# Queries and keys projected already turned, in three float32r terms, and the causal mask added within the row maximum

### What does this kernel compute?

```python
h = _layernorm(x) * (1 + ca) + sa
q = (h @ wq).reshape(B, T, H, Dh)
kv_up = ((h @ w_down) @ w_up).reshape(B, T, H, 2 * Dh)
k, v = (kv_up[..., :Dh], kv_up[..., Dh:])
q, k = _apply_rope(q, 0), _apply_rope(k, 0)        # pairs (x1, x2) -> (x1 cos - x2 sin, x1 sin + x2 cos)
scores = einsum('bqhd,bkhd->bhqk', q, k) * Dh ** -0.5
scores = where(causal, scores, -inf)
attn = softmax(scores, axis=-1)
out = einsum('bhqk,bkhd->bqhd', attn, v).reshape(B, T, H * Dh)
x = x + ga * (out @ wo)
# then: a routed feed-forward (64 experts), a second layer with attention and 8 experts
```

### What does the change do?

Queries and keys are now projected transposed, 512 tokens at a time, with the head dimension on the partitions, in four units per head (queries and keys of each half of the tokens); weights and inputs are split into a float32r high and low part, and three products stand for the float32 one. The scale of the scores moves into the query weights. The rotation works on 512 columns, with the two halves of the head dimension read across partitions, and nothing is transposed afterwards. A unit of the next head is projected in every odd step; its first two rotary products follow at the end of that step, the third at the end of the next, even one. GpSimd adds in the even step and splits in the odd one. The mask matmul is gone: one VectorE instruction adds a mask to all score columns, writes them back negated, and takes the row minimum; the exponential then has the scale -1. To make room in SBUF, the rotary buffers and the transposed probabilities lie in `hT`, `ckvT` and `wv_t`, whose contents are no longer needed by then, and the second layer's modulation row has a tensor of its own, allocated later.

```diff
-        w_q = [sb(f"w_q{b}", [P, KD, DH]) for b in range(2)]
-        w_k = [sb(f"w_k{b}", [P, DH]) for b in range(2)]
+        w_qk = sb("w_qk", [P, KD + 1, DH])
+        w_hi = [sb(f"w_hi{b}", [P, KD + 1, DH], F32R) for b in range(2)]
+        w_lo = [sb(f"w_lo{b}", [P, KD + 1, DH], F32R) for b in range(2)]
+        hT_hi, hT_lo = sb("hT_hi", [P, KD, T], F32R), sb("hT_lo", [P, KD, T], F32R)
+        ckvT_hi, ckvT_lo = sb("ckvT_hi", [P, T], F32R), sb("ckvT_lo", [P, T], F32R)
...
+        rope_a = [hT[:, 0, b * 512:(b + 1) * 512] for b in range(2)]
+        rope_b = [hT[:, 1, b * 512:(b + 1) * 512] for b in range(2)]
+        rope_r = [ckvT[:, b * 512:(b + 1) * 512] for b in range(2)]
+        probsT = [wv_t[:, b * NT:(b + 1) * NT, :] for b in range(2)]
...
+        def unit(h, i, u):
+
+            if i < 0:
+                h, i, u = h - 1, i + NT, 1 - u
+            return h + 1, 1 - u, i // 2, 4 * (h + 1) + i // 2
...
+        def half(j):
+            return slice(j // 2 * 512, (j // 2 + 1) * 512)
...
             def _(pe):
-                def project(h, i, u, n):
+                def project(h, u, j, n):
 
                     wait_pos(pe, ab_done, n)
-
-                    pe.wait_ge(w_ready[u], 16 * h + 32 - 16 * u)
-                    for k in range(KD):
-                        pe.matmul(pj_ps[:, 0:DH], hT[:, k, i * P:(i + 1) * P], w_q[u][:, k, :],
-                                  start=(k == 0), stop=(k == KD - 1))
-                    pe.matmul(pj_ps[:, DH:2 * DH], ckvT[:, i * P:(i + 1) * P], w_k[u][:],
-                              start=False, stop=True, skip_group_check=True).then_inc(proj_done, 1)
...
+                    if j == 0:
+                        pe.wait_ge(w_split, h + 1)
+                    parts = [(k, hT_hi[:, k, half(j)], hT_lo[:, k, half(j)]) for k in range(KD)]
+                    if j % 2:
+                        parts = [(KD, ckvT_hi[:, half(j)], ckvT_lo[:, half(j)])]
+                    for m, (k, x_h, x_l) in enumerate(parts):
+                        pe.matmul(pj_ps[:], w_hi[u][:, k, :], x_h, start=(m == 0), stop=False)
+                        pe.matmul(pj_ps[:], w_lo[u][:, k, :], x_h, start=False, stop=False)
+                        mm = pe.matmul(pj_ps[:], w_hi[u][:, k, :], x_l, start=False, stop=(m == len(parts) - 1))
+                    mm.then_inc(proj_done, 1)
...
-                        mm = pe.matmul(s_ps[i % 2][:, bank, d0 - lo:d0 - lo + P], ident_b[:], mask_b[:],
-                                       start=False, stop=True, skip_group_check=True)
                         mm.then_inc(s_ready, 1)
+                    if i % 2:
+                        hn, un, j, n = unit(h, i, u)
+                        if coming(hn):
+                            project(hn, un, j, n)
...
             def _(dve):
-                def rope_products(i, n, b):
+                def rope_first(j, n):
 
                     dve.wait_ge(proj_done, n + 1)
                     wait_pos(dve, rope_done, n - 1)
...
+                    dve.tensor_tensor(rope_a[j % 2], pj_ps[:], rope[:, 0, half(j)], ALU.mult)
+                    dve.tensor_tensor(rope_b[j % 2][0:P // 2], pj_ps[P // 2:P, :], rope[P // 2:P, 1, half(j)], ALU.mult)
+
+                def rope_second(j):
+                    dve.tensor_tensor(rope_b[j % 2][P // 2:P], pj_ps[0:P // 2, :], rope[0:P // 2, 1, half(j)], ALU.mult).then_inc(ab_done, 1)
...
-                        dve.tensor_reduce(nmax[:, i % 4:i % 4 + 1], scores_view(i % 2, i)[0], mybir.AxisListType.XY, ALU.max,
-                                          negate=True).then_inc(max_done, 1)
+                        dve.sem_inc(dve_steps, 1)
+                        view, parts = scores_view(i % 2, i)
+                        mask = mask_w[:, T - (i + 1) * P:T].rearrange("p (a c) -> p a c", a=len(parts))
+                        dve.tensor_tensor_reduce(view, view, mask, -1.0, 3e38, ALU.add, ALU.min,
+                                                 nmax[:, i % 4:i % 4 + 1]).then_inc(max_done, 1)
...
+                    if i % 2 == 0:
+                        hn, un, j, n = unit(h, i - 1, u)
+                        if coming(hn):
+                            rope_second(j)
+                    if i == 0 and coming(h + 1):
+                        split_weights(h + 1, 1 - u)
+                    if i % 2 == 1:
+                        hn, un, j, n = unit(h, i, u)
+                        if coming(hn):
+                            rope_first(j, n)
...
             def _(act):
+                def high_qk(u, j, n):
+                    act.wait_ge(rope_done, n + 1)
+                    act.activation(qk_hi[u][:, j % 2, half(j)], rope_r[j % 2], ACT.Copy).then_inc(qk_hi_done, 1)
...
                 def step(h, i, u):
                     g = h * NT + i
...
+                    if i % 2:
+                        hn, un, j, n = unit(h, i - 2, u)
+                        if coming(hn):
+                            high_qk(un, j, n)
+                    if i == 0 and coming(h + 1):
+                        high_weights(h + 1, 1 - u)
...
             def _(pool):
+                def rope_sum(j, n):
 
                     pool.wait_ge(ab_done, n + 1)
+                    pool.tensor_tensor(rope_r[j % 2], rope_a[j % 2], rope_b[j % 2], ALU.add).then_inc(rope_done, 1)
+
+                def split_qk(u, j, n):
+
+                    pool.wait_ge(qk_hi_done, n + 1)
+                    pool.tensor_tensor(qk_lo[u][:, j % 2, half(j)], rope_r[j % 2], qk_hi[u][:, j % 2, half(j)], ALU.subtract).then_inc(qk_split, 1)
```

More of the change, by code:

```diff
@@ L113, in _ @@
                     dve.wait_ge(mod_ready, n + 1)
-                    dve.tensor_copy(modv[:, 0, n * 512:(n + 1) * 512], ps[n][:]).then_inc(mod_copied, 1)
+                    dve.tensor_copy(modv[0][:, n * 512:(n + 1) * 512], ps[n][:]).then_inc(mod_copied, 1)
                 dve.wait_ge(mod_copied, 3)
-                finish_modulation(dve, modv[:, 0].rearrange("p (a b d) -> p a b d", a=2, b=3), gneg, gsign, gate_step)
+                finish_modulation(dve, modv[0][:].rearrange("p (a b d) -> p a b d", a=2, b=3), gneg, gsign, gate_step)
 class NormSems:
@@ L291, in _, with attention0 @@
                     act.activation(ckv[:, 4 * c:4 * c + 4, :], ps[2 + c][:].rearrange("p (n l) -> p n l", n=4), ACT.Copy).then_inc(ckv_copied, 1)
-def attention0(nc, src, hT, ckvT, ckv, outT, wv_t, wo, late_loaded, rope, rope_loaded, ident, ident_b, mask_b):
+def attention0(nc, src, hT, ckvT, ckv, outT, wv_t, wo, late_loaded, rope, rope_loaded, ident, mask_w):
     with ExitStack() as ctx:
@@ L309, in ps @@
             return ctx.enter_context(nc.psum_tensor(name, [P, 512], F32))
-        w_q = [sb(f"w_q{b}", [P, KD, DH]) for b in range(2)]
-        w_k = [sb(f"w_k{b}", [P, DH]) for b in range(2)]
+        w_qk = sb("w_qk", [P, KD + 1, DH])
[3 more added lines that the diff above has]
+        ckvT_hi, ckvT_lo = sb("ckvT_hi", [P, T], F32R), sb("ckvT_lo", [P, T], F32R)
         qk_hi = [sb(f"qk_hi{b}", [P, 2, T], F32R) for b in range(2)]
         qk_lo = [sb(f"qk_lo{b}", [P, 2, T], F32R) for b in range(2)]
[L315 to L320, removed]
+        probs = [sb(f"probs{b}", [P, (5 + b) * P]) for b in range(4)]
+        rope_a = [hT[:, 0, b * 512:(b + 1) * 512] for b in range(2)]
+        rope_b = [hT[:, 1, b * 512:(b + 1) * 512] for b in range(2)]
+        rope_r = [ckvT[:, b * 512:(b + 1) * 512] for b in range(2)]
+        probsT = [wv_t[:, b * NT:(b + 1) * NT, :] for b in range(2)]
         nmax, rowsum, rinv = sb("nmax", [P, 4]), sb("rowsum", [P, 4]), sb("rinv", [P, 4])
@@ L329, in sem @@
             return sems[-1]
-        w_ready = [sem("w_ready0"), sem("w_ready1")]
-        proj_done, ab_done, rope_done, qk_turned, qk_copied, qk_split = (
-            sem(n) for n in ("proj_done", "ab_done", "rope_done", "qk_turned", "qk_copied", "qk_split"))
+        w_ready = sem("w_ready")
+        x_hi, x_lo, x_lo1, w_hi_done, w_split = (sem(n) for n in ("x_hi", "x_lo", "x_lo1", "w_hi_done", "w_split"))
+        proj_done, ab_done, rope_done, qk_hi_done, qk_split = (
+            sem(n) for n in ("proj_done", "ab_done", "rope_done", "qk_hi_done", "qk_split"))
         s_ready, max_done, exp_done, recip_done, norm_done = (
@@ L337, in attention0 @@
         t_copied = [sem("t_copied0"), sem("t_copied1")]
-        pv_done, o_copied, pool_steps = sem("pv_done"), sem("o_copied"), sem("pool_steps")
+        pv_done, o_copied, pool_steps, dve_steps = sem("pv_done"), sem("o_copied"), sem("pool_steps"), sem("dve_steps")
         wov_ready, wov_copied = sem("wov_ready"), sem("wov_copied")
@@ L373, in real, with coming @@
             return not isinstance(h, int) or 0 <= h < H
+        def unit(h, i, u):
+            if i < 0:
+                h, i, u = h - 1, i + NT, 1 - u
+            return h + 1, 1 - u, i // 2, 4 * (h + 1) + i // 2
+        def coming(h):
+            return not isinstance(h, int) or 1 <= h < H
+        def half(j):
```

(142 more changed lines are left out.)

### Where does the old version spend its time?

One profiled execution on the slowest core, in us unless ns is written; L12 is line 12 of the kernel. 1 busy time (PEld: TensorE's weight loads), 2 busy tenths in 40 slices (PEclk: granted clock), 3 DMA queues, 4 the chain that ended last, 5 costly groups with the idle time before them and its releaser, 6 DMA issues. The chain is left out here.

```text
span 947.6 us, 18360 instructions
## 1 busy us (share of the span) xinstructions
PE 841.4 (89%) x6080; PEld 721.6 (76%) x6080; DVE 547.0 (58%) x1418; ACT 393.0 (41%) x906; POOL 372.8 (39%) x480
## 2 busy tenths in 40 slices
PE   4899999999999999999998954899378895999996
PEld 1489999999999999999888942566237684788886
DVE  4356666666665666666546537775763765454444
ACT  1275555555555656555562222222162313322221
POOL 0076566666656666666510001121210222334431
PEclk9799999999999999999999966899669795899998
DMA  7000000000000000000000082686200100111101
GB/s 299 18 9 10 10 9 8 0 8 8 8 8 8 8 0 8 8 8 0 1 1 1 1 287 70 184 283 208 87 0 1 62 1 1 53 59 47 50 25 44
DMA packets 23144, 45.07 MB, mean 48 GB/s; under 512 B 4288, under 2 KB 15936, under 8 KB 22464
## 3 DMA queue, kind: packets, MB, share of 16 engines
q1 hardware_dynamic: 22336, 42.45, 13.9%
q0 software_dynamic: 768, 2.10, 0.9%
HBM read 42.44 MB, written 2.10 MB: 47 GB/s over the span
## 5 line engine op out<-in xcount | busy, mean ns | idle before, releaser
L571 POOL TENSOR_TENSOR rope_r<-rope_a,rope_b 128x256 f32<-128x256 f32 x128 | 93.3, 729 | 194.5 <-DVE rope_b L489 161.2
L455 PE MATMUL o_ps<-probsT,ckv 128*128 128x128 f32 x1152 | 151.9, 277 | 1.9 <-DVE outT L517 0.5
L455 PEld LDWEIGHTS o_ps<-probsT,ckv 128*128 128x128 f32 x1152 | 138.6, 192 | 5.5 <-issue 4.7
L505 DVE TENSOR_REDUCE nmax<-s_ps 128x1 f32<-128x128 f32 (+7 forms) x128 | 96.5, 754 | 44.7 <-PE s_ps L433 44.5
L588 POOL TENSOR_SCALAR probs<-probs,rinv 128x128 f32<-128x128 f32 (+7 forms) x128 | 95.4, 745 | 10.5 <-DVE rinv L501 10.4
L554 ACT ACTIVATE probs<-s_ps,nmax 128x128 f32<-128x128 f32 (+7 forms) x128 | 94.7, 740 | 10.7 <-DVE nmax L505 6.7
L547 ACT ACTIVATE probsT<-t_ps 128x512 f32<-128x512 f32 (+3 forms) x128 | 66.2, 518 | 76.8 <-PE t_ps L443 75.7
L577 POOL TENSOR_TENSOR qk_lo<-turned,qk_hi 128x256 fp32r<-128x256 f32 x128 | 93.4, 730 | 4.7 <-ACT turned L534 4.7
L533 ACT ACTIVATE qk_hi<-o_ps 128x256 fp32r<-128x256 f32 x128 | 49.2, 385 | 92.3 <-PE o_ps L410 90.3
L443 PE MATMUL t_ps<-ident,probs 128*128 128x128 f32 x576 | 84.7, 274 | 0.2 <-POOL probs L588 0.2
L399 PE MATMUL pj_ps<-w_q,hT 128*128 128x128 f32 x512 | 79.4, 278 | 3.8 <-DMA w_k<-in_w_k 3.5
(11 more groups left out here) (267 smaller groups left out, 1928.1 us busy)
## 6 DMA issues: line engine op xcount, KB each, us to landing
e_up<-in_w_up SPq DMA_DIRECT2D x16, 768.0 KB, 5.1
e_dn<-in_w_dn SPq DMA_DIRECT2D x16, 384.0 KB, 6.4
wu<-in_w_up SPq DMA_DIRECT2D x14, 320.0 KB, 3.0
wo<-in_wo_p SPq DMA_DIRECT2D x1, 2048.0 KB, 10.3
w_q<-in_wq_split SPq DMA_DIRECT2D x16, 128.0 KB, 2.1
wd<-in_w_dn SPq DMA_DIRECT2D x14, 128.0 KB, 2.1
wmod<-in_L_wmod SPq DMA_DIRECT2D x1, 1536.0 KB, 6.3
wmod<-in_wmod_p SPq DMA_DIRECT2D x1, 1536.0 KB, 6.6
```

The costliest lines, as they stand in the source:

```text
L455: mm = pe.matmul(o_ps[:, 0:P], ckv[:, kb, :], probsT[tv % 2][:, kb, :], start=(kb == 0), stop=(kb == tv))
L505: dve.tensor_reduce(nmax[:, i % 4:i % 4 + 1], scores_view(i % 2, i)[0], mybir.AxisListType.XY, ALU.max, negate=True).then_inc(max_done, 1)
L571: pool.tensor_tensor(rope_r[r][:], rope_a[b][:], rope_b[b][:], ALU.add).then_inc(rope_done, 1)
```

### What were the times without the change?

| what | value |
|---|---|
| time, median of 3 runs | 949.34 us (949.18 to 950.0) |
| profiled execution: time, span | 949.69 us, 947.6 us |
| busy over the span: PE, DVE, ACT, POOL | 841.4, 547.0, 393.0, 372.8 us |
| mean granted TensorE clock | 0.927 of full speed |
| `s_ps` matmuls of L431 (three terms), x192 each | mean 398, 342 and 341 ns |
| `qk_lo` split on POOL, 128x256, x128 | mean 730 ns |

### What happened to the run time?

Slower: a run takes 2.7% more time than it did.

The changed kernel takes 974.64 us (970.76 to 979.06, 4 runs) against 949.44 us for the kernel before beside it: 1.0273 times as long, 95% interval 1.024 to 1.0306. The forecast was 926 us, faster.

A forecast was written before the change was run, and what follows sets the result against it. The prediction took TensorE as the head loop's limit, busy for 377.55 of 380 us. From 949 us it took 43 us of TensorE's saving and added 20 us of stalls: 926 us, range 905 to 946.

The forecast's parts named there:

- TensorE's saving: Head loop: TensorE saves 2.7 to 3.1 us a head, about 40 to 46 us over 15 heads.
- the 0.87 us: Each of a head's eight tiles: TensorE time of the float32 projection and two transposes taken out, 0.87 us.
- 1.3 us of stalls per head: Head loop: part of TensorE's saving comes back as stalls, 1.3 us per head, 20 us in all.
- a ring: Head loop, last rotation to next last rotation: about 6 us by estimate, as long as TensorE's two tiles.
- the start taken as even: Start of the kernel, where head 0 is split and projected: taken as even, no change in time.
- The way to "slower": Head loop: masked maximum at half the reduction's pace, 6 us more VectorE work per head, about 962 us; chance 0.11.

### Why was the prediction wrong?

**The main cause.** In every head TensorE stops ahead of the projections and waits for VectorE, which works off its queue in order. Ahead of a head's first projection it waits 2.6 us for the low part of the weights, which the change makes only one step earlier, behind a rotary product; ahead of the other three it waits about 1.5 us a head in all (19.3 us over the 13 heads of 380 us) for the third rotary product, which frees the only projection bank. With the weights split half a head earlier and the third product moved next to the first two, these waits were gone and the kernel took 900.19 us, 5.3% less than before (interval 5.0% to 5.6%), with all the arithmetic of the change in it. So the loss of 2.7% lies in where the change put VectorE's work, not in the work.

**Nearly right: TensorE's saving.** The forecast took the old projection and transposes out (0.87 us a tile), 18 float32r terms of 0.24 us a head in, and the mask's matmul out: 2.7 to 3.1 us a head, and a kernel near 905 us if nothing else waited. With both waits removed the kernel took 900, and the distance from one head's widest maximum to the next's, 27.4 us before, was 23.6: a saving of 3.8 us. Part of the difference is the 0.87 us, read at one tile: over 100 to 480 us that work took 0.90 us in the mean, and up to 1.05.

**Wrong: the step "1.3 us of stalls per head".** The stalls were 28.9 - 23.6 = 5.3 us a head, four times as much, and two things in the step failed. First, it left out the split of the next head's weights, which stands in the diff and in no term of the sum: 2.6 us a head, with 0.7 to 0.8 us for the clock behind it. Second, it took the stalls from a ring that runs from the third product through GpSimd's sum, ScalarE's rounding and exponential, and VectorE's reciprocal and masked maximum to the next third product. The trace does not show that ring holding anything up: in 380 us VectorE was idle for 3.8 us ahead of its reciprocals, which wait for the exponential. The third product was late because it stood last in VectorE's queue: at a head's third unit VectorE worked for 3.6 us without a pause between TensorE's output and the projection that waited. This wait took 1.5 us a head, near the forecast's 1.3 by luck; with the weights split earlier and nothing else changed it took 2.4 us (31.8 us over 13 heads). The two waits and the clock make 4.8 of the 5.3 us; the rest, 0.5 us, was not traced to one wait.

**Two waits at one place.** With the weights split earlier alone the kernel took 942 us, and with the third product moved alone 957 us: 33 and 17 us less than the changed kernel's 974.64. Together they gave 74. With either one removed, the other still stops the first projection of each head: of its 2.6 us of idle time 1.0 remained in the first case, and in the second it was 2.7, with the granted clock at 0.95 instead of 0.97. So the trace of the changed kernel, which names only the wait that ended last (33.6 us for the weights), prices neither.

**Wrong: the start taken as even.** The first scores come 3.9 us later, at 59.64 instead of 55.71 us; TensorE is idle for 2.99 us just ahead of them, until ScalarE has copied the last folded part of `wo`. That copy stands behind the rounding of head 0's last unit, for which ScalarE waits 2.05 us for GpSimd's sum. No run took the start apart.

**The way to "slower" was another one.** It was named as a masked maximum at half the pace. The trace shows 1,232 against 1,225 ns for 1,024 columns and 141 ns for the read; the kernel of 900 us has it in.

**The clock.** Behind the 2.6 us idle, in the stretch from 319 to 324 us, the granted clock was 0.66, a mix of the two levels of 2.4 and 1.2 GHz, and two matmuls stood 0.42 us apart instead of 0.24. It fell in every second head, although the wait was the same; why not in each, no run shows. With TensorE kept busy by seven useless matmuls during most of the wait, it stayed at 1.00 and the kernel took 967.84 us: about 7 of the 25 us. The Trainium skill, "TensorE: Matmul & The Clock Gate", Part 1, lists these two levels as the two states of the clock gate. The two spacings agree roughly: they are 1.75 times apart, where the levels are twice.

### What carries over to other kernels?

List every operation that a diff adds to an in-order engine, the ones made once per loop too, and ask of each which engine waits for it and how much stands ahead of it in the queue; work needed at a loop's first step belongs half a round earlier. Where two producers are due at one wait, the trace names only the later one: price them by removing both, not one. And a saving on the bottleneck engine counts only as far as the engines that feed it run ahead of it.

### What did the runs show that was not expected?

A VectorE subtraction with both inputs in SBUF is held up by a GpSimd operation that reads SBUF: 128 columns took 1,351 ns beside GpSimd's sum and 279 ns when the order kept them apart. Whichever started first went on: the weights' other split, started 0.05 us ahead of the sum, kept its 0.42 us, and the sum took 1.49 us instead of 1.28. The Trainium skill, "SBUF — State Buffer", section "Who interferes with whom", says that a VectorE instruction with two SBUF inputs contends with a GpSimd instruction that reads SBUF, and that the issue order decides who blocks; the two durations agree. In the kernel of 900 us the subtraction still took 1,374 ns, and no engine waited for it: the hold-up cost time only where TensorE stood behind it.
